# Keys and values spread per pair of tiles straight from PSUM, last feed-forward summed in PSUM, expert rows by one-hot, and 12 of 16 row-maximum subtractions on GpSimd

### Which function is being tuned?

```python
x = L0(x, itok_B_0_15)     # down to 32, gelu, expert matrix by index, up to 128, + x, layernorm
x = L1(x, mask, itok_B_34_63, fside)
#   x = _ln(src) * (1 + scale) + shift      (scale, shift from a timestep embedding)
#   scores = q k^T / sqrt(8) + attention_bias, masked; probs = softmax(scores); 16 heads of width 8
#   x = x + (ctx @ Wo + bo);  h = _ln(x) * g2 + beta2
#   x + (_gelu2(h @ W1 + b1) @ W2 + b2)
x = L2(x, itok_B_0_7)      # gelu(x @ Wi[e] + bi[e]) @ Wo[e] + bo[e] + x, layernorm with gamma[e], beta[e]
x = L3(x, gate)
#   h = layernorm(x); causal attention; x1 = x + attn_out
#   h2 = layernorm(x1, gamma2, beta2); ff = gelu(h2 @ W1 + b1) @ W2 + b2
#   x + g * (x1 + ff - x)
```

### What was edited?

Steps go, merge or move, and all four orders are laid anew:

- `ke` and `ve` go. `kx` and `vx` read PSUM directly, for a pair of tiles, on VectorE (one instruction of 1024 or 512 columns a pair) or on ScalarE (four instructions a pair). Of 8 pairs of keys 6 are on VectorE, of 8 pairs of values 3.
- The gain and shift of the first layernorm, in SBUF rows before, are put into PSUM by a matmul with ones (`w_gain`).
- `fo3` sums into the PSUM bank of `wo3`; the `base` step goes.
- Expert rows are picked by a one-hot of the expert number (`oh2t`) from one table loaded three times over, in place of a matmul (`w_bi`) and a ScalarE copy (`w_bic`); the bias rows that are the same for all tokens are added by one matmul a pair.
- 12 of the 16 subtractions of the row maximum (`sub`) are on GpSimd, and so is the mask addition that was on VectorE (`fm.2`).
- Five slots for expert weights in place of four, up to four loads in flight after the first 16.
- 14 matmuls on dummy data (`fill`) in the first part of TensorE's order.

```diff
-W_SLOTS = 4
+W_SLOTS = 5
+IN_FLIGHT = 4
 DVE_ORDER = """
-w_oh0.0 w_ang.0 w_selc.0 w_sbc.0 ebias.0 w_embc.0 res0.0 res0.1 stat_a.0 stat_a.1 aff_a.0 stat_b.0 aff_a.1
+w_oh0.0 w_ang.0 w_selc.0 w_selc.1 w_sbc.0 ebias.0 res0.0 stat_a.0 w_embc.0 res0.1 aff_a.0 stat_b.0 aff_b.0
...
 ACT_ORDER = """
-evpt3.7 evpt3.6 ev_g.2 act3.5 act3.4 rstd_g.3 ev_g.3 act3.6 act3.7
+act3.2 act3.1 act3.3 rstd_g.2 rstd_g.3 act3.5 act3.6 act3.4 act3.7
...
 POOL_ORDER = """
-xub.0 xub.1 w_oh3f.0 xub.3 w_oh2.0 w_neg.0 xub.2 w_oh3.0 w_bqs.0 w_pre.0 fm.0 fm.1 w_rows.0 fm.7 fm.5 fm.3 fm.4
-w_bis.0 fm.6
+w_pre.0 w_oh3f.0 xub.1 xub.0 w_bqs.0 w_oh2.0 w_neg.0 fm.0 xub.3 fm.1 xub.2 w_rows.0 fm.2 sub1.0 sub1.1 w_pick.0
+fm.3 w_bis.0 fm.6 sub1.2 fm.5 fm.7 fm.4 sub1.5 sub1.4 sub1.6 sub3.3 sub3.2 sub3.4 sub3.5 sub3.7 sub3.6
-FILL = {}
+FILL = {0: 3, 1: 5, 2: 1, 3: 5}
...
+                elif name == "w_gain":
+                    mm = pe.matmul(dst[:, 0:2 * D], ones[:], gain0[:], start=True, stop=True)
...
+                elif name in ("kx1", "kx3"):
+                    for h in range(H4):
+                        ins = act.activation(kex[:, i, h, :], bank("qk" + layer, i)[:, 2 * P:4 * P], ACT.Identity,
+                                             bias=bkm[:, 0 if layer == "1" else 1, h:h + 1], scale=col("head_mask", h, 1))
+                elif name in ("vx1", "vx3"):
+                    for h in range(H4):
+                        part = slice(h * S, (h + 1) * S)
+                        ins = act.activation(
+                            vbd[part, t0:t1].rearrange("p t b g w -> p (t b g) w")[:, :, h * DH:(h + 1) * DH],
+                            bank("v" + layer, i, 2 * P)[part].rearrange("p (n d) -> p n d", d=DH), ACT.Copy)
...
                 elif name == "aff_a":
-                    dve.wait_ge(loaded["rows"], 16)
-                    ins = normed("a", i, lambda n: g0, lambda n: be0)
+                    ready(dve, "w_gain", t1)
+                    gain = bank("w_gain", i // 2, 2 * D)
+                    ins = normed("a", i, lambda n: gain[:, 0:D], lambda n: gain[:, D:2 * D])
...
-                    ready(dve, "ke" + layer, i + 1)
-                    ins = dve.tensor_tensor(kex[:, i], kt[:, i, None, :].broadcast_to([P, H4, P]),
-                                            col("head_mask")[:, :, None].broadcast_to([P, H4, P]), ALU.mult)
+                    keys = bank("qk" + layer, i)[:, None, 2 * P:4 * P]
+                    ins = dve.scalar_tensor_tensor(kex[:, i], keys.broadcast_to([P, H4, 2 * P]),
+                                                   bqk[:, 0 if layer == "1" else 1, 1:2],
+                                                   col("head_mask")[:, :, None].broadcast_to([P, H4, 2 * P]), ALU.add, ALU.mult)
...
-                elif name == "base":
-                    ready(dve, "wo3", t1)
+                elif name == "gate":
+                    ready(dve, "fo3", t1)
                     for n, t in enumerate(ts):
-                        ins = dve.scalar_tensor_tensor(x_in[:, t, :], bank("wo3", i)[:, n * D:(n + 1) * D], gate[:, t:t + 1],
+                        ins = dve.scalar_tensor_tensor(res[:, t, :], bank("wo3", i)[:, n * D:(n + 1) * D], gate[:, t:t + 1],
                                                        res[:, t, :], ALU.mult, ALU.add)
```

More of the change, by code:

```diff
@@ new lines @@
+e2.5@7 e2.4@2 sc3.3@3 tr_d.3@0 pt3.0@7 pt3.1@2 gb.2@0 v3.1@1 e1.6@3 ctx3.0@7 e1.7@1 sc3.2@2 et.6@7 ct3.0@0
+tr_f.2@6 et.7@1 e2.6@7 wo3.0@1 e2.7@6 qk3.2@7 pt3.3@6 pt3.2@0 gb.3@2 ctx3.1@0 v3.2@6 tr_f.3@7 sc3.4@2 ct3.1@0
+qk3.3@7 sc3.5@2 tr_g.0@6 wo3.1@0 ff3.0@6 sc3.7@2 v3.3@7 ff3.1@6 sc3.6@2 fo3.0@1 pt3.4@2 pt3.5@3 tr_g.1@4 pt3.7@5
+ctx3.2@2 pt3.6@4 ff3.2@7 ct3.2@2 ctx3.3@4 ff3.3@5 wo3.2@7 ct3.3@6 fo3.2@0 wo3.3@6 fo3.1@1 tr_g.2@5 fo3.3@0
+ff3.4@5 tr_g.3@4 ff3.5@2 ff3.6@4 ff3.7@1 fo3.6@6 fo3.4@7 fo3.7@6 fo3.5@7
@@ new lines @@
+pt1.3:qe1 fo1.0:act1 ctx1.1:evpt1 sc1.5:qe1 sc1.5:kx1 sc1.5:sb1 tr_d.0:res2 wo1.1:evct1 e1.0:ev_d sc1.6:cn1
+sc1.6:vx1 e1.1:sb1 et.0:eve1 tr_c.1:sb1 pt1.5:sb1 et.1:eve1 e2.1:gelu2 ctx1.2:evpt1 fo1.2:act1 ctx1.3:evpt1
+tr_d.1:res2 wo1.2:evct1 e1.2:ev_d et.2:eve1 ct1.3:cn1 et.3:aff_e ff1.4:ev_c wo1.3:evct1 e2.2:gelu2 tr_f.0:sb1
+e2.3:sb1 gb.1:res3 v3.0:res1 tr_c.3:ev_f ff1.7:ev_c sc3.0:sb1 sc3.0:act1 sc3.0:qe3 sc3.0:kx3 tr_d.2:res2
+ff1.6:vx3 e1.5:ev_d fo1.6:act1 et.5:eve1 et.4:eve1 tr_f.1:act1 qk3.1:ev_f e2.4:gelu2 sc3.3:sb3 tr_d.3:res2
@@ L152 @@
+v3.1:qe3 v3.1:kx3 ctx3.0:evpt3 sc3.2:evpt3 sc3.2:sb3 ct3.0:aff_e tr_f.2:sb3 et.7:eve1 e2.6:gelu2 pt3.2:evct3
+gb.3:sb3 ctx3.1:evpt3 v3.2:evpt3 tr_f.3:qe3 tr_f.3:kx3 sc3.4:aff_e sc3.4:sb3 ct3.1:cn3 qk3.3:ev_f wo3.1:evct3
+ff3.0:ev_g sc3.7:sb3 v3.3:qe3 v3.3:kx3 pt3.5:sb3 tr_g.1:sb3 pt3.7:sb3 ctx3.2:evpt3 pt3.6:ev_g ct3.2:cn3
+ctx3.3:evpt3 ff3.3:evpt3 wo3.3:evct3 tr_g.2:act3 ff3.4:ev_g tr_g.3:cn3 ff3.5:evct3 ff3.6:ev_g
 """
@@ L159 @@
     "w_emb": ("w_embc",),
-    "w_bi": ("w_bic",),
+    "w_gain": ("aff_a",),
     "down": ("gelu0",),
@@ L165 @@
     "tr_b": ("ev_b",),
-    "qk1": ("qe1", "ke1"),
-    "v1": ("ve1",),
+    "qk1": ("qe1", "kx1"),
+    "v1": ("vx1",),
     "sc1": ("sb1",),
@@ L181 @@
     "tr_f": ("ev_f",),
-    "qk3": ("qe3", "ke3"),
-    "v3": ("ve3",),
+    "qk3": ("qe3", "kx3"),
+    "v3": ("vx3",),
     "sc3": ("sb3",),
@@ L187, with AHEAD @@
     "ct3": ("evct3",),
-    "wo3": ("res4", "base"),
+    "wo3": ("gate",),
     "tr_g": ("ev_g",),
     "ff3": ("act3",),
-    "fo3": ("gate",),
 }
-BANKS = {"w_sel": 2, "w_bi": 2, "up": 4, "sc1": 4, "sc3": 4}
+BANKS = {"up": 4, "sc1": 4, "sc3": 4}
+def AHEAD(i):
+    return 2 if i < 16 else IN_FLIGHT
 def steps(text):
@@ L210, in banks_of @@
         first[name, unit] = bank
-        if name in TWO_PARTS and unit % 2:
+        if name == "fo3" or name == "fo1" and unit % 2:
             before[name, unit] = []
@@ L281, in build @@
         tab = sb("tab", [P, NCOL])
-        rows = sb("rows", [P, 3 * D])
+        up_b = sb("up_b", [P, D])
+        gain0 = sb("gain0", [1, 2 * D])
+        ones = sb("ones", [1, P])
         up4 = sb("up4", [P, D])
@@ L285, in build @@
         idx1 = sb("idx1", [P, B], I32)
-        idx2 = sb("idx2", [E2, B], I32)
+        idx2 = sb("idx2", [K3, B], I32)
+        iota32 = sb("iota32", [K3, 1])
         gate = sb("gate", [P, NT])
@@ L300, in build @@
         ident = col("ident")
-        g0, be0, up_b = (rows[:, i * D:(i + 1) * D] for i in range(3))
         f0 = sb("f0", [E0 + 1, 3, B])
@@ L359, in build @@
                   ("xt", "xt_rest", "x", "x_rest", "cvec", "ident", "w_ada", "causal", "wqkv1", "tab1", "tab3", "up_b",
-                   "rows", "experts0", "idx0", "idx1", "idx2", "up4", "ada_b", "evec2", "brows", "gate", "mask", "bqk",
+                   "gain0", "iota32", "experts0", "idx0", "idx1", "idx2", "up4", "ada_b", "evec2", "brows", "gate", "mask", "bqk",
                    "eye", "down_b")}
         fs_landed = [sem(f"fs_landed_{t}") for t in range(NT)]
-        wl_landed = [sem(f"wl_landed_{b}") for b in range(2)]
+        wl_landed = [sem(f"wl_landed_{b}") for b in range(IN_FLIGHT)]
         idle_ready = sem("idle_ready")
+        experts_known = sem("experts_known")
         preset = sem("preset")
@@ L381, in weights @@
         def weights(eng, t):
-            for b in range(2):
-                eng.wait_ge(wl_landed[b], 16 * (NB // 2) * (t + 1))
+            for b in range(IN_FLIGHT):
+                eng.wait_ge(wl_landed[b], 16 * (NB // IN_FLIGHT) * (t + 1))
         def bank_free(pe, name, i):
@@ L395, in bank, with pair @@
             return ps[:, BANK_OF[name, i], 0:n]
+        def pair(name, i):
+            return ps[:, BANK_OF[name, i], 0:2 * D].rearrange("p (n d) -> p n d", n=2)
         def tiles_of(name, i):
@@ L466, in _, with add_expert_rows, add_rows @@
                 pe.matmul(ps[:, 7, :], idle_bf[:, 0:P], idle_bf[:], start=True, stop=True)
-            def add_rows(dst, t, table, lo, n, start=False):
-                return pe.matmul(dst, oh3[:, t].rearrange("k b s -> k (b s)"), table[:, lo:lo + n],
-                                 start=start, stop=False)
+            def add_expert_rows(dst, t, lo, n):
+                return pe.matmul(dst, oh2t[:, t].rearrange("k b s -> k (b s)"), ex3[:, lo:lo + n], start=True, stop=False)
+            def add_rows(name, i, lo, start):
+                return pe.matmul(pair(name, i), pick_row[:], brow3[:, None, lo:lo + D].broadcast_to([K3, 2, D]),
+                                 start=start, stop=False, skip_group_check=True)
             for name, i in steps(PE_ORDER):
@@ L485, in _ @@
                     ready(pe, "w_oh0", 1)
-                    for n in range(2):
-                        mm = pe.matmul(ps[:, BANK_OF[name, i] + n, :], oh0[:].rearrange("e j b -> e (j b)"),
-                                       experts0[:, n * 512:(n + 1) * 512], start=True, stop=True)
+                    mm = pe.matmul(dst, oh0[:].rearrange("e j b -> e (j b)"), experts0[:, i * 512:(i + 1) * 512],
```

(79 more changed lines are left out.)

230 lines of the change are left out of this document (89 added, 141 removed), and 6 rows, old and new, of the table GRAIN.

### What does the profiler show before the change?

How to read it: one execution, slowest core, us unless ns; L and a number is a source line. 1 busy time by engine, 2 the same in 40 slices (tenths; PEclk the granted TensorE clock), 3 DMA queues, 4 the chain that set the end, 5 groups by cost and what they waited for, 6 DMA issues and landing times.

```text
span 159.7 us, 5895 instructions
## 1 busy us (share of the span) xinstructions
PE 135.1 (85%) x2467; PEld 92.5 (58%) x2467; DVE 128.5 (80%) x346; ACT 100.3 (63%) x195; POOL 27.1 (17%) x35
## 2 busy tenths in 40 slices
PE   6987705996867999999799979998969997998892
PEld 2334403653644684778648656676845575686782
DVE  3448999799899969979997979889796997797631
ACT  0563702528304796888867785959947777689680
POOL 1066999500890000000000000000000000000000
PEclk9999999997555599999999999999999999999999
DMA  2799996665575740007573874767000000001021
GB/s 62 202 352 290 381 378 171 254 234 157 214 252 203 222 164 2 4 4 253 187 232 144 264 233 157 242 173 245 4 0 6 6 0 4 4 0 36 1 66 33
DMA packets 11209, 23.31 MB, mean 146 GB/s; under 512 B 2478, under 2 KB 5526, under 8 KB 11183
## 3 DMA queue, kind: packets, MB, share of 16 engines
q1 hardware_dynamic: 10050, 22.81, 43.6%
q10 hardware_dynamic: 1133, 0.13, 0.6%
HBM read 22.41 MB, written 0.52 MB: 144 GB/s over the span
## 4 chain that ended last, share of the span: by engine, by line
PE 45%; DVE 32%; ACT 17%; issue 4%; POOL 0%; DVEq 0%; POOLq 0%
DVE nrm L798 7%; ACT L682 6%; PE ps L618 5%; PE ps L561 5%; DVE res L802 4%; PE ps L588 4%; PE ps L630 4%; PE ps L639 4%; ACT pt L753 3%; DVE bn L867 3%; PE ps L582 3%; DVE mx L950 3%; PE ps L650 3%; PE ps L466 3%; PE ps L597 2%
## 5 line engine op out<-in xcount | busy, mean ns | idle before, releaser
L682 ACT ACT_TABLE_LOAD x26 | 33.4, 1283 | 6.2 <-issue 5.7
L709 ACT ACTIVATE lnv<-mv,eps 128x2 f32<-128x2 f32 x24 | 7.0, 293 | 23.3 <-DVE mv L870 22.9
L618 PE MATMUL ps<-xt,tab 128*128 128x256 f32 x64 | 17.9, 411 | 0.1
L630 PE MATMUL ps<-tab,pt 128*128 128x128 f32 x128 | 17.2, 280 | 0.8 <-issue 0.8
L630 PEld LDWEIGHTS ps<-tab,pt 128*128 128x128 f32 x128 | 15.4, 192 | 1.2 <-issue 1.2
L753 ACT ACTIVATE pt<-ps,tab 128x256 f32<-128x256 f32 x32 | 13.1, 476 | 1.9 <-PE ps L618 1.8
L561 PE MATMUL ps<-xt,tab 128*128 128x256 f32 x32 | 11.0, 474 | 3.4 <-DVE res L965 2.5
L891 DVE TENSOR_TENSOR kex<-kt,tab 128x512 f32<-128x512 f32 x16 | 11.1, 712 | 3.2 <-ACT kt L726 3.2
L618 PEld LDWEIGHTS ps<-xt,tab 128*128 128x128 f32 x64 | 11.9, 202 | 2.4 <-ACT xt L746 0.6
L731 ACT ACTIVATE sc<-sc 128x512 f32<-128x512 f32 x16 | 9.6, 624 | 2.8 <-DVE sc L913 2.7
L897 DVE TENSOR_TENSOR vbd<-vt,tab 128x512 f32<-128x512 f32 x16 | 10.8, 682 | 0.4 <-ACT vt L734 0.4
(11 more groups left out here) (131 smaller groups left out, 265.3 us busy)
## 6 DMA issues: line engine op xcount, KB each, us to landing
wexp<-in_wexp SPq DMA_DIRECT2D x32, 512.0 KB, 4.3
sc<-in_fside SPq DMA_DIRECT2D x8, 256.0 KB, 6.4
tab<-in_tab SPq DMA_DIRECT2D x1, 768.0 KB, 7.4
tab<-in_tab SPq DMA_DIRECT2D x1, 576.0 KB, 7.3
xt<-in_xt SPq DMA_DIRECT2D x2, 256.0 KB, 4.4
x_in<-in_x SPq DMA_DIRECT2D x2, 256.0 KB, 5.2
out<-res SPq DMA_DIRECT2D x4, 128.0 KB, 1.9
tab<-in_tab SPq DMA_DIRECT2D x1, 192.0 KB, 5.0
```

The lines of the kernel that those rows point to most:

```text
L618: mm = pe.matmul(dst[:, n * 2 * P:(n + 1) * 2 * P], col("w1" + layer, (2 * half + n) * P, P), tok, start=True, stop=True)
L630: mm = pe.matmul(dst[:, n * D:(n + 1) * D], hg[:, u, c, n * P:(n + 1) * P], col("w2" + layer, c * D, D), start=False, stop=(c == C - 1), s ...
L682: act.preload_act_table_set(of)
```

### What were the times without the change?

| | |
|---|---|
| time, median of 3 runs | 163.19 us (162.98 to 164.9) |
| the profiled execution, its own time | 161.53 us |
| its span | 159.7 us |
| TensorE (PE) busy | 135.1 us, 85% |
| VectorE (DVE) busy | 128.5 us, 80% |
| ScalarE (ACT) busy | 100.3 us, 63%, of it 33.4 us in 26 table loads |
| GpSimd (POOL) busy | 27.1 us, 17% |
| chain that ended last | PE 45%, DVE 32%, ACT 17%, issue 4% |

### Did it help?

Run time went down by 6.8%.

The kernel after takes 153.02 us (median of 10 runs, 150.79 to 154.1) against 163.11 us in the runs of the kernel before that it was compared with. The ratio is 0.932, with a 95% interval of 0.926 to 0.938: about 7% faster. The ratios here leave disturbed executions out and the medians do not, so both are given where they disagree.

A forecast was written before the change was run, and what follows sets the result against it. The prediction took VectorE to set the time at the start and TensorE nearly to do so from about 60 us. Its terms summed as 163.2 - 8 - 3 - 2 + 1 = 151 us, range 145 to 158.

The forecast's parts named there:

- VectorE's stretched steps at the start: First layernorm's affine steps and a mask addition on VectorE, beside busy GpSimd: about 10 us shorter on the chain, 8 counted.
- dummy matmuls: TensorE, 40 to 60 us: with shorter gaps they should lift the granted clock of 0.62, worth about 3 us.
- 1 us of latency at the end: Last two tiles: longer latency gives back 1 us.
- The rest of the span: Fewer key and value copies, 12 subtractions off VectorE (8.2 us of its work): 2 us counted, TensorE being nearly full.
- The rival: 12 GpSimd subtractions each hold VectorE about 1.3 us, ScalarE copies delay exponentials: 16 us back, 165 us; within 2% 0.11, slower 0.05.

### Why the prediction had the total and missed two of its terms

The prediction was 151 us, in a range of 145 to 158, and the kernel took 153.0 us. Direction and size are right, the size in part by luck. The sum behind it had four terms: 8 us from VectorE's stretched steps at the start, 3 us from a higher TensorE clock through dummy matmuls, 2 us from relief in the rest, and 1 us of latency at the end given back.

**The main cause as measured.** TensorE no longer waits for VectorE's steps that GpSimd stretches at the start, and a new order, which needs the expert weights earlier, keeps it fed in the rest. Its idle time fell from 24.6 to 14.2 us while its work stayed at 134 to 135 us (without the dummy matmuls too: 13.7 us idle). 7.0 us of this went before the first feed-forward matmul. The two longest waits of TensorE in the kernel before were for VectorE, behind its stretched layernorm steps and its mask addition (us in total, times, longest):

```profile
PE ps L534 <- DVE hid L854: 5.6, 1, 5.6
PE ps L561 <- DVE res L965: 2.5, 1, 2.5
```

Both are gone, and the longest wait for VectorE after is one of 1.6 us for the first one-hots. The operand in PSUM was tested by itself: with the first layernorm's gain alone back in SBUF the kernel took 156.6 us, 3.6 us more (2.5 us by the ratios of the two kernels to the kernel before; such a difference is open by some 2 us), and TensorE waited 1.9 us for one such step. That the mask addition left VectorE was not tested by itself.

The rest of the span lost 3.5 us of idle time and 3.3 us of work, part of that because TensorE was still slow in the first 2 us of this stretch before. The new order moves the expert steps forward here, and it needs the earlier weights for that: with only the fifth slot and the four loads in flight taken back, the kernel took 159.7 us, 6.7 us more (5.2 us by the ratios), with one wait of 5.4 us of TensorE for weights. The kernel before had no such wait, so the slots are what the new order rests on, and not a loss of the old one that went. The same holds for the subtractions: with all 12 back on VectorE the kernel took 159.0 us (6.0 us more), of which one subtraction of 4.60 us in place of 0.69 us shows 3.9 us, but in the kernel before none stretched so (682 ns on average). The dummy matmuls took about 7 us away again: without them the kernel took 146.1 us. Such differences of single undone parts are no sum, since the parts act on each other.

**VectorE's stretched steps at the start: right in kind, 8 us expected, 4.6 us at the first feed-forward matmul.** The affine steps fell to 341 ns as forecast, and TensorE's idle time up to there fell by 7.0 us; 2.4 us of more TensorE work, dummy matmuls among it, took the difference. What the step left out is that the change makes new meetings. A GpSimd memset of 3.94 us at the start stretches VectorE's first cast from 0.17 to 2.53 us; with the memset moved the cast takes 0.17 us, and the kernel took 151.3 us, a gain of 1.7 us that is not clear of the noise. A subtraction that stayed on VectorE takes 1.76 us at 48.9 us, beside three mask additions. The Trainium skill, page "SBUF — State Buffer", section "SBUF: two separate sides", calls the port pair that VectorE and GpSimd share an exclusive lock, held for the whole instruction; VectorE takes it in a 2-port perf mode or with two inputs in SBUF, the latter only against a GpSimd instruction that reads SBUF. The traces agree for the steps with two inputs: 341 ns with one operand in PSUM, and 4.60 us for a subtraction with both in SBUF in the kernel with all subtractions on VectorE. They go further in one point: GpSimd then ran one step of 2.27 us and mask additions of 1.3 us each, so VectorE was held across several in a row.

**The dummy matmuls: expected -3 us, measured about +7 us.** This is the step with the wrong sign. It read the granted clock of 0.62 between 40 and 60 us as a speed to be lifted there, no row gave it the 3 us, and it set no cost against it. TensorE did become fast sooner, for a long stretch from 43 us on after and from some 54 us on before, but most of that comes without the dummies: they bring it forward by some 3 us and have put the work back by 3.2 us at 38 us, since each takes 0.48 us at the slow speed in front of real work. Without them the long fast stretch still starts some 8 us earlier than before.

**The rest of the span: 2 - 1 = 1 us expected, 6.8 us between the traces.** The step looked for it in VectorE's relief. Ten subtractions put back on VectorE (6.9 us of its work) cost 0.3 us by the medians and 0.4 us by the ratios. The separate key and value copies put back cost 0.9 us by the medians and 3.4 us by the ratios, so their share stays open. The new order of the expert steps and the weight slots that it rests on were given no term, though the trace of before shows the room: from 60 to 80 us the DMA engines were 0.28 busy, and the queue that issues the weights stood 14.5 us waiting for a slot, with weights still being loaded at 108 us.

**The 1 us of latency at the end** did not show: two of those ten subtractions are the last two tiles', and the place of all ten moved the time by 0.3 us, too little to tell from nothing.

**The rival** had each subtraction on GpSimd hold VectorE for 1.3 us, 16 us in all, for 165 us. The 12 took 1052 ns each, and the kernel got faster. After 60 us GpSimd runs nothing but seven of them, and VectorE's steps there that read PSUM keep their time (340 ns for the affine ones). Near the start the reverse was measured: without the subtractions between them, GpSimd's mask additions held VectorE longest.

**So the total was helped by luck.** The dummies came out about 10 us worse than their term and all else together some 8 us better: without the dummy matmuls the change gives 17 us, where the other terms had 9 us.

### What carries over to other kernels?

Where VectorE and GpSimd both work, list the VectorE instructions whose inputs are all in SBUF and compare each with its twin elsewhere in the trace; a stretched one is cured by an operand in PSUM or by moving GpSimd's step, and each cure has to be checked for the next meeting that it makes. When a new order pulls steps forward, look first at what feeds them: an idle stretch in the DMA row with weights still to come may be a missing buffer, and here putting two constants back cost 5 us or more. Put dummy matmuls only where TensorE would be idle for certain, and try the kernel without them: here they took 0.48 us each at the slow speed, against 0.26 us at the fast one, and stood in front of real work.

### What did the runs show of the hardware that was not expected?

The record of the granted clock did not tell TensorE's speed in the first 45 us. In the kernel with four weight slots the stretch from 28 to 46 us has a granted clock of 1.00 (2.4 GHz):

```profile
28.00:46.00 18.00, 16.55 (x268) 10.45 (x268) 11.91 (x42) 9.37 (x24) 10.35 (x9) 1.00 0.64 207
```

and inside it, in TensorE's timeline, the instructions of 256 columns run at the slow time, and after it at the fast one:

```profile
40.87 2.08 PE L570 MATMUL ps<-xt,tab 128*128 128x256 f32 x4
...
47.91 1.13 PE L570 MATMUL ps<-xt,tab 128*128 128x256 f32 x4
```

In the kernel after the same step takes 2.05 us at 21.5 us with a granted clock of 0.50 (1.2 GHz). In the kernel before it takes 2.04 us at 27.1 us with a granted clock of 1.00. So the fall of the recorded clock in the first half, which the page shows between before and after, does not by itself tell of a slower TensorE; the durations are what counts. By them the kernel before was fast from some 31 to 37 us (four instructions of 256 columns in 1.02 us at 35.4 us), and the kernel after only for some 2 us from 29.4 us on. The Trainium skill, page "TensorE: Matmul & The Clock Gate", section "Seeing it yourself", warns that the clock events in a trace have been seen to be unreliable; this case agrees, with 2.08 us for four instructions at a recorded 1.00 and 2.05 us at 0.50.

TensorE also stood still once for 2.0 us in the kernel after (at 114.0 us) with nothing that the profile shows to wait for, and for 2.1 to 3.1 us in five of the nine kernels of the experiments (2.3 us with four slots, 3.1 us in the kernel before with its gain in PSUM). In the other four the longest such pause is 1.3 us, and in the kernel before 0.8 us. What causes it was not tried.
